# Identity in both weights, M from PSUM, and a new order of loads and of N's sums, in a two-layer LoRA kernel

### What is the reference?

```python
x = x + x @ W0.T + 2.0 * experts(x)     # top 2 of 8 experts, rank 16, gates from logits x @ Wr.T + language bias
x = x + x @ W1.T + 0.5 * labelers(x)    # rank 32, lora_A picked by the labeler of the row, lora_B shared
```

### What was edited?

The identity is added to the left weight too, in the same VectorE instruction, so that M's high and low parts are taken from PSUM and N needs no addition of `a1_raw`. In the first row block, the two left blocks that come with the first transfer are now the last two, and the engines that split them and the right half are exchanged. On the queue, weight block 2 waits for block 0, `a1` and block 3 wait for block 1, and x waits for block 2. `n_out` is shared between ScalarE and VectorE and stands ahead of x's second half and of the masks. Two of three short warm-up matmuls are gone.

```diff
-    WARMUPS, SHORT_WARMUPS = 7, 3
+    WARMUPS, SHORT_WARMUPS = 7, 1
...
-        FIRST, SPLIT = 2 * P, LW - 2 * P
+        FIRST = range(NB - 2, NB)
+        SPLIT = LW - 2 * P
... sync
-            for k in range(1, K):
-                sp.dma_start(lr_raw[:, k, :], lr[:, k, :]).then_inc(lr_in[k], 16)
-                if k == 2:
-                    sp.dma_start(a1_raw[:, :, :], a1t).then_inc(a1_in, 16)
+            sp.dma_start(lr_raw[:, 1, :], lr[:, 1, :]).then_inc(lr_in[1], 16)
+            sp.wait_ge(rest_in, 16)
+            sp.dma_start(lr_raw[:, 2, :], lr[:, 2, :]).then_inc(lr_in[2], 16)
+            sp.wait_ge(lr_in[1], 16)
+            sp.dma_start(a1_raw[:, :, :], a1t).then_inc(a1_in, 16)
+            sp.dma_start(lr_raw[:, 3, :], lr[:, 3, :]).then_inc(lr_in[3], 16)
+            sp.wait_ge(lr_in[2], 16)
... scalar
-            hi(r_hi[:, 0, HALF:D], r_raw(0, HALF, D), r0_hi_ok)
+            for j in FIRST:
+                hi(l_hi[:, 0, blk(j)], l0_first[:, (j - FIRST[0]) * P:(j - FIRST[0] + 1) * P], l0_first_hi_ok)
             act.wait_ge(rest_in, 16)
-            hi(l_hi[:, 0, FIRST:LW], l0_rest, l0_rest_hi_ok)
             act.wait_ge(eye_ok, 1)
-            hi(r_hi[:, 0, 0:HALF], r_raw(0, 0, HALF), r0_hi_ok)
+            hi(l_hi[:, 0, 0:SPLIT], l0_rest, l0_rest_hi_ok)
+            hi(r_hi[:, 0, 0:HALF], r_raw(0, 0, HALF), r0_low_hi_ok)
...
-            for c in range(CH):
-                for k in range(K):
+            def x_half(c, ks):
+                for k in ks:
...
+            def n_out(j):
+                act.wait_ge(n_done, j + 1)
+                act.activation(n_part[:, j, :], n_bank(j)[:, 0:LR], ACT.Copy).then_inc(n_part_ok, 1)
...
+            x_half(0, range(K))
+            act.wait_ge(aw_in, 16)
+            hi(nw_hi[:, :, 0:AW], aw_raw[:, :, :], aw_hi_ok)
+            n_out(0)
+            for j in range(1, NB):
+                n_out(j)
+                n_half(j - 1)
+            n_half(K)
+            x_half(1, range(0, 2))
             def m_half(j):
-                act.wait_ge(m_full_ok, j + 1)
-                hi(m_hi[:, j, :], r_raw(j), m_hi_ok)
+                act.wait_ge(m_done, j + 1)
+                hi(m_hi[:, j, :], bank[j], m_hi_ok)
...
             m_half(0)
+            x_half(1, range(2, K))
             m_half(1)
... vector
-                diagonal = r_raw(k, k * P, (k + 1) * P)
-                dve.tensor_tensor(diagonal, diagonal, ident[:, :], ALU.add).then_inc(eye_ok, 1)
+                blocks = lr_raw[:, k, :].rearrange("p (b c) -> p b c", c=P)
+                both = blocks[:, 0:4:3, :] if k == 0 else blocks[:, k:k + NB + 1:NB, :]
+                dve.tensor_tensor(both, both, ident[:, :].unsqueeze(1).to_broadcast([P, 2, P]), ALU.add).then_inc(eye_ok, 1)
...
-            dve.tensor_copy(l_hi[:, 0, 0:FIRST], l0_first).then_inc(l0_first_hi_ok, 1)
-            dve.wait_ge(r0_hi_ok, 1)
+            dve.tensor_copy(r_hi[:, 0, HALF:D], r_raw(0, HALF, D)).then_inc(r0_high_hi_ok, 1)
+            dve.wait_ge(r0_high_hi_ok, 1)
... the masks (lang_hot, lab_hot, lang_bias, lab_mask) move from here to behind m_half(3)
             def n_out(j):
-                dve.wait_ge(n_done, j + 1)
-                if j < K:
-                    dve.tensor_tensor(n_part[:, j, :], n_bank(j)[:, 0:LR], a1_raw[:, j, :], ALU.add).then_inc(n_part_ok, 1)
-                else:
-                    dve.tensor_copy(n_part[:, j, :], n_bank(j)[:, 0:LR]).then_inc(n_part_ok, 1)
                 dve.wait_ge(n_part_ok, j + 1)
                 dve.tensor_tensor(n_full[:, j, :], n_bank(j)[:, LR:2 * LR], n_part[:, j, :], ALU.add).then_inc(n_full_ok, 1)
...
-            def m_out(j):
-                dve.wait_ge(m_done, j + 1)
-                dve.tensor_tensor(r_raw(j), bank[j], r_raw(j), ALU.add).then_inc(m_full_ok, 1)
             def m_half(j):
                 dve.wait_ge(m_hi_ok, j + 1)
-                lo(m_lo[:, j, :], r_raw(j), m_hi[:, j, :], m_lo_ok)
-            x_half(1, range(0, 2))
+                lo(m_lo[:, j, :], bank[j], m_hi[:, j, :], m_lo_ok)
             n_out(0)
...
             n_half(4)
-            m_out(0)
-            m_out(1)
+            x_half(1, range(0, 2))
+            m_half(0)
             x_half(1, range(2, K))
-            m_out(2)
-            m_out(3)
-            m_half(0)
             m_half(1)
... tensor: in the first step, first = blocks 3 and 4 instead of 0 and 1
-            first, rest = range(2), range(2, NB)
+            rest = range(FIRST[0])
```

More of the change, by code:

```diff
@@ L133, in build @@
         l0_first_hi_ok, l0_rest_hi_ok = sem("l0_first_hi_ok"), sem("l0_rest_hi_ok")
-        l0_lo_ok, r0_hi_ok, r0_lo_ok = sem("l0_lo_ok"), sem("r0_hi_ok"), sem("r0_lo_ok")
+        r0_high_hi_ok, r0_low_hi_ok = sem("r0_high_hi_ok"), sem("r0_low_hi_ok")
+        l0_lo_ok, r0_lo_ok = sem("l0_lo_ok"), sem("r0_lo_ok")
         l_hi_ok, l_lo_ok, r_hi_ok, r_lo_ok = sem("l_hi_ok"), sem("l_lo_ok"), sem("r_hi_ok"), sem("r_lo_ok")
@@ L142, in build @@
                                                           sem("n_hi_ok"), sem("n_lo_ok"))
-        m_done, m_full_ok, m_hi_ok, m_lo_ok = sem("m_done"), sem("m_full_ok"), sem("m_hi_ok"), sem("m_lo_ok")
+        m_done, m_hi_ok, m_lo_ok = sem("m_done"), sem("m_hi_ok"), sem("m_lo_ok")
         c_hi_ok, c_lo_ok = sem("c_hi_ok"), sem("c_lo_ok")
@@ L226, in _ @@
                 hi(r_hi[:, k, :], r_raw(k), r_hi_ok)
-                act.wait_ge(lr_in[k], 16)
                 hi(l_hi[:, k, :], l_raw(k), l_hi_ok)
@@ L231, in _, with n_half @@
                     hi(a1_split[:, :, 0, :], a1_raw[:, :, :], a1_hi_ok)
-            for c in range(CH):
-                for k in range(K):
+            def x_half(c, ks):
+                for k in ks:
                     act.wait_ge(x_in[c][k], 16)
                     hi(x_hi[:, k, toks(c)], xy[:, k, toks(c)], x_hi_ok)
[L237 to L241, removed]
+            def n_out(j):
+                act.wait_ge(n_done, j + 1)
+                act.activation(n_part[:, j, :], n_bank(j)[:, 0:LR], ACT.Copy).then_inc(n_part_ok, 1)
+            def n_half(j):
                 act.wait_ge(n_full_ok, j + 1)
-                hi(nw_hi[:, j, AW:NW], n_full[:, j, :], n_hi_ok)
-            act.wait_ge(n_full_ok, NB)
-            hi(d_split[:, 0, :], n_full[:, K, :], n_hi_ok)
+                hi(nw_hi[:, j, AW:NW] if j < K else d_split[:, 0, :], n_full[:, j, :], n_hi_ok)
+            x_half(0, range(K))
[7 more added lines that the diff above has]
+            x_half(1, range(0, 2))
             def m_half(j):
-                act.wait_ge(m_full_ok, j + 1)
-                hi(m_hi[:, j, :], r_raw(j), m_hi_ok)
+                act.wait_ge(m_done, j + 1)
+                hi(m_hi[:, j, :], bank[j], m_hi_ok)
             def h_out(t):
@@ L303, in add_eye @@
                 dve.wait_ge(lr_in[k] if k > 0 else rest_in, 16)
-                diagonal = r_raw(k, k * P, (k + 1) * P)
-                dve.tensor_tensor(diagonal, diagonal, ident[:, :], ALU.add).then_inc(eye_ok, 1)
+                blocks = lr_raw[:, k, :].rearrange("p (b c) -> p b c", c=P)
+                both = blocks[:, 0:4:3, :] if k == 0 else blocks[:, k:k + NB + 1:NB, :]
+                dve.tensor_tensor(both, both, ident[:, :].unsqueeze(1).to_broadcast([P, 2, P]), ALU.add).then_inc(eye_ok, 1)
             dve.memset(zeros[:, :], 0.0).then_inc(zeros_set, 1)
             dve.wait_ge(first_in, 16)
-            dve.tensor_copy(l_hi[:, 0, 0:FIRST], l0_first).then_inc(l0_first_hi_ok, 1)
-            dve.wait_ge(r0_hi_ok, 1)
+            dve.tensor_copy(r_hi[:, 0, HALF:D], r_raw(0, HALF, D)).then_inc(r0_high_hi_ok, 1)
+            dve.wait_ge(r0_high_hi_ok, 1)
             lo(r_lo[:, 0, HALF:D], r_raw(0, HALF, D), r_hi[:, 0, HALF:D], r0_lo_ok)
-            dve.wait_ge(l0_first_hi_ok, 1)
-            lo(l_lo[:, 0, 0:FIRST], l0_first, l_hi[:, 0, 0:FIRST], l0_lo_ok)
+            dve.wait_ge(l0_first_hi_ok, 2)
+            lo(l_lo[:, 0, SPLIT:LW], l0_first, l_hi[:, 0, SPLIT:LW], l0_lo_ok)
             dve.wait_ge(ident_set, 2)
@@ L316, in _ @@
             dve.wait_ge(l0_rest_hi_ok, 1)
-            lo(l_lo[:, 0, FIRST:LW], l0_rest, l_hi[:, 0, FIRST:LW], l0_lo_ok)
-            dve.wait_ge(r0_hi_ok, 2)
+            lo(l_lo[:, 0, 0:SPLIT], l0_rest, l_hi[:, 0, 0:SPLIT], l0_lo_ok)
+            dve.wait_ge(r0_low_hi_ok, 1)
             lo(r_lo[:, 0, 0:HALF], r_raw(0, 0, HALF), r_hi[:, 0, 0:HALF], r0_lo_ok)
@@ L339, in _ @@
             lo(nw_lo[:, :, 0:AW], aw_raw[:, :, :], nw_hi[:, :, 0:AW], aw_lo_ok)
[L341 to L349, removed]
-            def n_out(j):
-                dve.wait_ge(n_done, j + 1)
-                if j < K:
-                    dve.tensor_tensor(n_part[:, j, :], n_bank(j)[:, 0:LR], a1_raw[:, j, :], ALU.add).then_inc(n_part_ok, 1)
-                else:
-                    dve.tensor_copy(n_part[:, j, :], n_bank(j)[:, 0:LR]).then_inc(n_part_ok, 1)
+            def n_out(j):
                 dve.wait_ge(n_part_ok, j + 1)
@@ L396, in _ @@
             m_half(3)
```

(40 more changed lines are left out.)

### What does the profiler show before the change?

The page is one execution under the profiler, slowest core; times in us unless marked ns, Lnnn a source line. Parts: engine busy times, 40 slices in busy tenths (PEclk is TensorE's granted clock), DMA queues, the critical chain, the costliest instruction groups (busy, mean ns, idle before and its releaser), DMA issues.

```text
span 74.5 us, 1049 instructions
## 1 busy us (share of the span) xinstructions
PE 70.1 (94%) x394; PEld 61.1 (82%) x394; DVE 45.8 (61%) x123; ACT 26.0 (35%) x51; POOL 0.8 (1%) x8
## 2 busy tenths in 40 slices
PE   4999899999799999999999999999999999999960
PEld 1389688889698899999998988878888888888950
DVE  0091589999998998339705999973439970213200
ACT  6260698996242846223233300005041000305020
POOL 4000000000000000000000000000000000000000
PEclk9999999999999999999999999999999999999999
DMA  0998999981000000000000000000006900000842
GB/s 11 308 326 323 382 357 398 400 273 57 0 0 0 0 0 0 0 0 4 0 9 0 0 0 0 0 0 0 0 0 242 330 0 0 0 0 0 323 169 70
DMA packets 3716, 7.42 MB, mean 100 GB/s; under 512 B 544, under 2 KB 800, under 8 KB 3712
## 3 DMA queue, kind: packets, MB, share of 16 engines
q1 hardware_dynamic: 3712, 7.37, 27.7%
HBM read 5.27 MB, written 2.10 MB: 99 GB/s over the span
## 4 chain that ended last, share of the span: by engine, by line
PE 70%; DMA 11%; ACT 7%; DVE 5%; SPq 3%; issue 1%
PE ps L494 68%; DMA lr_raw<-in_lr 11%; ACT x_hi L213 4%; DVE x_lo L300 3%; PE ps L547 1%; PE ps L534 1%; SPq L184 1%; DVE nw_lo L300 1%; ACT r_hi L213 1%; ACT l_hi L213 1%; ACT nw_hi L213 1%; SPq L186 1%; SPq L182 1%; ACT xy L270 1%; SPq L181 1%
## 5 line engine op out<-in xcount | busy, mean ns | idle before, releaser
L494 PE MATMUL ps<-x_hi,m_hi 128*128 128x512 f32 (+1 forms) x36 | 13.5, 375 | 0.0
L494 PE MATMUL ps<-x_hi,m_lo 128*128 128x512 f32 (+1 forms) x36 | 13.2, 367 | 0.0
L494 PE MATMUL ps<-x_lo,m_hi 128*128 128x512 f32 (+1 forms) x36 | 13.2, 366 | 0.0
L494 PE MATMUL ps<-nw_hi,x_hi 128*128 128x296 f32 x32 | 9.6, 301 | 0.0
L494 PE MATMUL ps<-nw_lo,x_hi 128*128 128x296 f32 x32 | 9.6, 299 | 0.0
L494 PE MATMUL ps<-nw_hi,x_lo 128*128 128x296 f32 x32 | 9.5, 298 | 0.0
L494 PEld LDWEIGHTS ps<-x_hi,m_lo 128*128 128x128 f32 x36 | 6.8, 188 | 1.2
L494 PEld LDWEIGHTS ps<-x_lo,m_hi 128*128 128x128 f32 x36 | 6.8, 189 | 1.0
L494 PEld LDWEIGHTS ps<-x_hi,m_hi 128*128 128x128 f32 x36 | 6.8, 188 | 1.0
L494 PE MATMUL ps<-r_hi,l_hi 128*128 128x512 f32 (+1 forms) x25 | 7.0, 381 | 0.4 <-ACT l_hi L213 0.4
L213 ACT ACTIVATE lowT<-ps 96x512 fp32r<-96x512 f32 x2 | 1.2, 594 | 16.8 <-PE ps L547 16.8
(11 more groups left out here) (85 smaller groups left out, 115.2 us busy)
## 6 DMA issues: line engine op xcount, KB each, us to landing
xy<-in_x SPq DMA_DIRECT2D x8, 256.0 KB, 7.6
out<-xy SPq DMA_DIRECT2D x7, 256.0 KB, 2.4
lr_raw<-in_lr SPq DMA_DIRECT2D x3, 576.0 KB, 7.0
lr_raw<-in_lr SPq DMA_DIRECT2D x1, 320.0 KB, 3.1
a_raw<-in_a1t SPq DMA_DIRECT2D x1, 320.0 KB, 7.3
aw_raw<-in_aw SPq DMA_DIRECT2D x1, 272.0 KB, 7.7
lr_raw<-in_lr SPq DMA_DIRECT2D x1, 256.0 KB, 2.8
out<-xy SPq DMA_DIRECT2D x2, 128.0 KB, 1.7
```

What stands on the lines that cost most here:

```text
L494: return nc.tensor.matmul(to, stationary, moving, start=start, stop=stop)
```

### How fast was the old version?

| | before |
|---|---|
| median of 3 runs | 76.18 us (75.98 to 76.68) |
| the profiled execution | 76.69 us, its span 74.5 us |
| TensorE matmuls busy | 70.1 us, 94% of the span |
| VectorE busy | 45.8 us, 61% |
| ScalarE busy | 26.0 us, 35% |

### What was expected?

TensorE was taken to bound the kernel where the change acts. The terms 0.69 + 0.37 - 0.15 + 0.1 gave 1.0 us, from 76.18 to 75.2 us, between 74.7 and 75.9.

### Did it help?

The edit saved 1.1% of the run time.

The changed kernel took 75.34 us (median of 6 executions, 75.19 to 76.24) beside 76.53 us for the kernel before in the same comparison. The ratio is 0.9887, 95% interval 0.9839 to 0.9936: 0.86 us of 76.2, 0.5 to 1.2.

The account below looks back on a forecast made before the run.

Parts of the forecast that it names:

- N's fourth block, 0.69 us: Inside N on TensorE: with VectorE's x second half and masks moved behind the addition, the whole 0.69 us wait is won.
- The second weight step, 0.37 us from transfers held back: Before k=1: fewer transfers at once land the block near 6.3, l_hi is ready before TensorE, winning 0.37 us or slightly more.
- the adverse case: Held-back transfers land fourth weight block, a1 and x over 1.5 us later; TensorE stalls around N: 76.8 us; slower, 0.07.
- The first step, minus 0.15 and plus 0.1: First weight step: two-block identity addition delays l_hi's copy, costing about 0.15 us; earlier start with fewer warm-ups returns about 0.1.
- M from PSUM brings nothing by itself: Taking M straight from PSUM shortens VectorE and ScalarE behind a busy TensorE, so it wins nothing by itself.

### Why was the prediction right, and which of its steps was not?

The forecast was 75.2 us, within 74.7 to 75.9, from 76.18; 75.34 was measured, with a ratio of 0.9887 (0.9839 to 0.9936), 0.86 us. The total held, in part by luck: one of its two large terms was not won, and a gain of the same size that was in no term took its place.

**N's fourth block, 0.69 us: right, and the main cause of the gain.** The forecast said that TensorE waited there only because VectorE had x's second half and the masks ahead of N's first sum, and that all of the wait would be won. With nothing but x's second half moved behind the sums, the kernel before took 0.9858 (0.9776 to 0.9939) of its time in three executions. In its profile the fourth block moved from 19.87 to 19.21, without a wait, and the end followed by 0.7 us; the median span fell by 0.7, and by 0.65 with the whole change. The masks had stayed ahead of the sums there, so x's part alone had made the wait. The first sum was forecast to be ready near 18.2 in the changed kernel; it began at 17.96, took 0.3 us and was ready near 18.3.

**The second weight step, 0.37 us from transfers held back: the step that failed.** The profiles do show it 0.41 us earlier (9.26 to 8.85). But the changed kernel with all loads issued at once has the same start (8.88), the same span (73.4) and ratios of 0.9883 and 0.9858, against 0.9887 and 0.9866 with the waits. So the waits gained nothing that nine executions on each side can show (median spans 73.6 with them, 73.4 without). The wait for weight block 1 that I read in the one profile of before, whose span of 74.5 us is 0.3 over its median, was treated as a property of the kernel; block 1's landing was 7.5 in two profiles with all loads at once and 7.0 in a third. Nor was the size of the wait one: with x's part moved, TensorE had done its first step at 8.22 instead of 8.89 and idled 1.02 us there instead of 0.37, for the same start (9.24 and 9.26). The landing was estimated at 6.3 with one other transfer beside it; in four profiles with the waits the addition behind it began at 6.88 to 7.04, beside 7.01 with all loads queued. Why it is 7.5 in the other two stays open.

**What took its place: 0.37 us outside the recorded span, in no term.** The forecast set gaps between rows equal to time. The median span fell by 0.65 us, about what N's block was to give; the time of the same executions fell by 1.03. The rest was the distance between time and span, 2.10 to 2.21 us in every execution of the kernel before and of its variants, 1.74 to 1.82 in every one of the changed kernel and of its variants. The order of the sums and the waits between loads are not its cause, for either was tried on both sides without moving it. It came with what was never separated: the identity in both weights, M from PSUM, ScalarE's share of N's sums, the new first step and two warm-ups less. Which of them stays open.

**What the waits cost: not in the sum.** They were priced only in the adverse case, as a load that comes over 1.5 us late. In fact some 0.6 us was enough to matter: with the waits alone, the kernel before became slower, 1.0108 (1.0034 to 1.0182), since the fourth weight block was there 0.67 us later (11.98 instead of 11.31) and VectorE reached N's first sum at 19.80 instead of 19.14. The new order of VectorE's work hides this, with little room.

**The first step, minus 0.15 and plus 0.1: durations right, cost too small.** The double addition took 0.42 us (forecast 0.45), l_hi's copy began at 5.02 (5.2) and TensorE idled 0.46 us for it. TensorE had done this step at 8.69, against 8.22 in the profile with only x's part moved: 0.47 us later, not 0.05. It cost nothing there, because the second step waited for block 1 in both. Of two profiles of the changed kernel, one has the first step on the path, where TensorE idled 0.19 us for the copy and then never again; in the other the landing of block 1 covers it.

**M from PSUM brings nothing by itself: not shown.** VectorE's busy time fell by 3.0 us, and within the span the kernel that kept every addition for M and only moved x's part did as well (median 73.5 against 73.55). But M from PSUM is among what came with the 0.37 us outside the span, and with the waits and the new order but no identity in the left weight the kernel took 0.9966 (0.9919 to 1.0014). And the changed kernel with the old order still took 0.9904 (0.9828 to 0.998), 0.4 us of it in the span. I gave ScalarE's share of N's sums no term of its own; it may shorten the same wait by about 0.35 us, an inference from durations. Two cures of one wait do not add.

### What carries over to other kernels?

Where TensorE idles for a buffer, look at what stands ahead of the releasing instruction in its engine's program: moving one 1.3 us piece of work that is not due yet won here, within the span, what the whole rewrite won there. A wait ahead of another engine's wait cannot be cashed in: price the last wait first, then what each earlier one adds to it. Before a gap of 0.4 us is put in a sum, compare the profiled span with the spans of the other executions, for a load's landing can differ by that much: in two executions of the changed kernel the fourth weight block was there at 11.77 and 12.42. And subtract the span from the time before and after: what changes there is in no row.

### What did the runs show of the hardware?

Holding transfers back cost bandwidth as well as order. Between 6.0 and 8.7 us the DMA engines moved 352 GB/s in the kernel before, 345 GB/s in the changed one with all loads issued at once, and 268 GB/s in it with the waits, where one 576 KB transfer was for a time all that was under way. The next ones were issued only at 6.98 and 7.35, and the first of these, 320 KB, landed 2.9 us after its issue. The Trainium skill ("DMA: Bandwidth & Descriptors", section "Anatomy of one DMA — SWDGE (gpsimd) path") gives a DMA that GpSimd issues about 2.0 us of fixed time beside bytes over 436 GB/s. By that page I estimate 2.8 us for 320 KB. The 2.9 us here are close, but this load was issued by SyncE and had others beside it, so it is no test of the fit.

TensorE's pace at the start of the work differs between executions of one kernel. In one profile of the changed kernel two matmuls of 256 columns took 0.43 us (4.61 to 5.04), in the other 0.26 us (4.39 to 4.65), with a granted clock of 1.00 recorded for both stretches; five later ones take 0.60 us (6.40 to 7.00). That is the pace of 1.2 GHz and of 2.4 GHz, after the same warm-up matmuls since 0.99 us. The Trainium skill ("TensorE: Matmul & The Clock Gate", section "Wait — 56ns, not 53.3ns?") has matmuls start N / 1.2 GHz apart on a cold array and N / 2.4 GHz plus about 2.5 ns on a warm one, which is 0.21 and 0.11 us for 256 columns; the trace has 0.22, and 0.12 to 0.13. The same page ("What's actually happening") says that the number of cold matmuls varies from run to run, and the two profiles agree.
